# Sorting edge records in 32 groups on TensorE and scattering them in units of four, in a graph and experts kernel

## The diff under test

The second count, the rank and the degrees stage are replaced by one stage, `sort_edges`. The edges are cut in two halves of 16 blocks, 32 groups in all. In each group every tile's records begin at a multiple of four, so that a group has 7 x 128 units of four records. VectorE scans the hits as before; TensorE turns the places (26 matmuls of two columns a block), and one-hot products move the three words of each record to its place in SBUF (52 matmuls a block). The scatter writes units of four records, 7 indirect DMAs a group and 224 in all. The zero fill stands beside the sort, on ScalarE's queue. The degrees stand beside the first dispatch. A record has three words and not four; the second aggregation has 434 blocks and 482 steps, not 416 and 464.

```diff
+RUN = 4
+SORTS = HALVES * RANK_BLOCKS
+UNITS = -(-(RANK_LEN + TILES * (RUN - 1)) // (RUN * P))
+HIGH = UNITS * RUN
+FIELDS = 3
+BATCH = RANK_COLS // 2
+REC1_ROWS = SORTS * UNITS * RUN * P
+MOST1 = EDGES + SORTS * TILES * (RUN - 1)
+BLOCKS1 = -(-MOST1 // WIDTH)
+STEPS1 = MOST1 // WIDTH + TILES
...
-REC1 = 4
+REC1 = 3
...
-def rank(c, name, ids, consts, base, posrec, ident, pos_flat):
+def sort_edges(c, name, ids, consts, vals, sorted_, dest, tab, beside=None):
...
+            def count_runs(k):
                 u = k % 2
                 dve.wait_ge(loaded[k % B], 16 * HALVES * (k // B + 1))
+                if k >= 2:
+                    dve.wait_ge(placed, k - 1)
+                nc.vector.tensor_scalar(hit[:, u], ids_b[:, k % B], bucket[:, 0:1], None, ALU.is_equal).then_inc(hits, 1)
+                dve.wait_ge(hits, k + 1)
+                nc.vector.tensor_tensor_scan(run[:, u], unit[:], hit[:, u], 0.0, ALU.mult, ALU.add).then_inc(scanned, 1)
+                dve.wait_ge(scanned, k + 1)
+                nc.vector.tensor_scalar(runs_i[:, 0, k:k + 1], run[:, u, RANK_LEN - 1:RANK_LEN], float(RUN - 1), None, ALU.add).then_inc(numbered, 1)
+                dve.wait_ge(numbered, 3 * k + 1)
+                nc.vector.tensor_scalar(runs_i[:, 1, k:k + 1], runs_i[:, 0, k:k + 1], RUN.bit_length() - 1, None,
+                                        ALU.arith_shift_right).then_inc(numbered, 1)
+                dve.wait_ge(numbered, 3 * k + 2)
+                nc.vector.tensor_copy(runs[:, k:k + 1], runs_i[:, 1, k:k + 1]).then_inc(numbered, 1)
+            def put(k):
+                u = k % 2
+                dve.wait_ge(based, k + 1)
+                nc.vector.tensor_copy(first[:, k:k + 1], pu[u][:, 0:1])
+                nc.vector.tensor_scalar(before_first[:, k:k + 1], pu[u][:, 0:1], float(RUN), -1.0, ALU.mult, ALU.add).then_inc(based_kept, 1)
+                dve.wait_ge(based_kept, k + 1)
                 if k >= 1:
+                    dve.wait_ge(positioned, k)
+                nc.vector.scalar_tensor_tensor(place[:], run[:, u], before_first[:, k:k + 1], hit[:, u], ALU.add, ALU.mult).then_inc(placed, 1)
+            def split_positions(k):
+                dve.wait_ge(positioned, k + 1)
+                at = pp[k % 2][:, 0:HALVES * RANK_COLS].rearrange("p (c h) -> p h c", h=HALVES)
                 if k >= 1:
+                    dve.wait_ge(picked, k * 4)
+                nc.vector.tensor_copy(pos_i[:], at).then_inc(split, 1)
+                dve.wait_ge(split, 4 * k + 1)
+                nc.vector.tensor_scalar(part_i[:, 0], pos_i[:], RUN.bit_length() - 1, None, ALU.arith_shift_right)
+                nc.vector.tensor_scalar(part_i[:, 1], pos_i[:], (RUN * P).bit_length() - 1, None, ALU.arith_shift_right)
+                nc.vector.tensor_scalar(part_i[:, 2], pos_i[:], RUN - 1, None, ALU.bitwise_and).then_inc(split, 1)
+                dve.wait_ge(split, 4 * k + 2)
+                nc.vector.tensor_scalar(part_i[:, 3], part_i[:, 0], P - 1, None, ALU.bitwise_and)
+                nc.vector.tensor_copy(part[:], part_i[:, 1:3]).then_inc(split, 1)
+                dve.wait_ge(split, 4 * k + 3)
+                nc.vector.tensor_copy(lo[:], part_i[:, 3])
+                nc.vector.scalar_tensor_tensor(hi[:], part[:, 0], float(RUN), part[:, 1], ALU.mult, ALU.add).then_inc(split, 1)
+                dve.wait_ge(split, 4 * k + 4)
+            def pick(k):
+                for b in range(4):
+                    h, c0, n, v = b // 2, b % 2 * BATCH, k * 4 + b, b % 2
+                    if n >= 2:
+                        dve.wait_ge(multiplied, n - 1)
+                    cols = slice(c0, c0 + BATCH)
+                    nc.vector.tensor_tensor(pick_hi[:, v], node_ids[:, 0:HIGH].unsqueeze(1).broadcast_to([P, BATCH, HIGH]),
+                                            hi[:, h, cols].unsqueeze(2).broadcast_to([P, BATCH, HIGH]), ALU.is_equal).then_inc(weighted, 1)
+                    nc.vector.tensor_tensor(pick_lo[:, v], node_ids[:, 0:P].unsqueeze(1).broadcast_to([P, BATCH, P]),
+                                            lo[:, h, cols].unsqueeze(2).broadcast_to([P, BATCH, P]), ALU.is_equal)
+                    dve.wait_ge(weighted, n + 1)
+                    j = h * (COLS // HALVES) + k * RANK_COLS + c0
+                    nc.vector.tensor_tensor(moved[:, v], pick_hi[:, v].unsqueeze(2).broadcast_to([P, BATCH, FIELDS, HIGH]),
+                                            vals[:, :, j:j + BATCH].rearrange("p f c -> p c f").unsqueeze(3).broadcast_to([P, BATCH, FIELDS, HIGH]),
+                                            ALU.mult).then_inc(picked, 1)
+            for k in range(K + 2):
+                if k < K:
+                    count_runs(k)
+                if 1 <= k <= K:
+                    put(k - 1)
                 if k >= 2:
+                    split_positions(k - 2)
+                    pick(k - 2)
...
+            dve.wait_ge(based_kept, K)
+            dve.wait_ge(numbered, 3 * K)
+            then(nc.vector.tensor_tensor(end[:, 0], first[:], runs[:], ALU.add))
...
+            then(nc.vector.tensor_tensor(end[:, 5], end[:, 4], first[:], ALU.subtract))
+            dve.wait_ge(product, 2)
+            for h in range(HALVES):
+                last = nc.vector.tensor_scalar(leap[:, :, h], pu[1][:, 0:K], halves[:, h:h + 1], None, ALU.mult)
+            last.then_inc(leapt, 1)
+            for k in range(K + 1):
+                if k < K:
+                    if k >= 2:
+                        dve.wait_ge(sent, k - 1)
+                    nc.vector.tensor_scalar(ge[:, k % 2], node_ids[:, 0:UNITS * P], first[:, k:k + 1], None, ALU.is_ge).then_inc(reached, 1)
+                if k >= 1:
+                    dve.wait_ge(sent, k)
+                    at = pp[(k - 1) % 2][:, 0:UNITS * HALVES].rearrange("p (j h) -> p h j", h=HALVES)
+                    nc.vector.tensor_tensor(dest[:, :, k - 1], at, unit_of[:].unsqueeze(1).broadcast_to([P, HALVES, UNITS]),
+                                            ALU.add).then_inc(kept, 1)
+            dve.wait_ge(copied, SORTS)
+            nc.vector.tensor_copy(sorted_[:, :, :, 1], dst[:])
+            steps_of.rows(nc, dve, then, tot[:, 1:2], 8 - (RUN.bit_length() - 1), product, 3)
+            steps_of.table(nc, then)
         @block.tensor
         def _(pe):
+            for k in range(K + 2):
+                if k < K:
+                    pe.wait_ge(numbered, 3 * k + 3)
+                    if k >= 2:
+                        pe.wait_ge(based_kept, k - 1)
+                    nc.tensor.matmul(pu[k % 2][:, 0:1], consts["within"][:], runs[:, k:k + 1], start=True, stop=True).then_inc(based, 1)
+                if 1 <= k <= K:
+                    q = k - 1
+                    pe.wait_ge(placed, q + 1)
+                    if q >= 2:
+                        pe.wait_ge(split, 4 * (q - 2) + 1)
+                    for n in range(RANK_COLS):
+                        last = nc.tensor.matmul(pp[q % 2][:, n * HALVES:(n + 1) * HALVES], place[:, n * P:(n + 1) * P], halves[:], start=True, stop=True)
+                    last.then_inc(positioned, 1)
+                if k >= 2:
+                    q = k - 2
+                    for b in range(4):
+                        h, v = b // 2, b % 2
+                        pe.wait_ge(picked, q * 4 + b + 1)
+                        if v == 0 and q >= 1:
+                            pe.wait_ge(copied, (q - 1) * 2 + h + 1)
+                        for n in range(BATCH):
+                            last = nc.tensor.matmul(ps[h][:, 0:FIELDS * HIGH], pick_lo[:, v, n],
+                                                    moved[:, v, n].rearrange("p f q -> p (f q)"),
+                                                    start=v == 0 and n == 0, stop=v == 1 and n == BATCH - 1)
+                        last.then_inc(multiplied, 1)
...
+            pe.wait_ge(leapt, 1)
+            for k in range(K):
+                pe.wait_ge(reached, k + 1)
+                if k >= 2:
+                    pe.wait_ge(kept, k - 1)
+                for j in range(UNITS):
+                    last = nc.tensor.matmul(pp[k % 2][:, j * HALVES:(j + 1) * HALVES], ge[:, k % 2, j * P:(j + 1) * P], leap[:, k], start=True, stop=True)
+                last.then_inc(sent, 1)
+            pe.wait_ge(small_done, 8 + StepTable.BEFORE_PRODUCT)
+            steps_of.products(nc).then_inc(product, 1)
         @block.scalar
         def _(act):
+            for k in range(K):
+                for h in range(HALVES):
+                    act.wait_ge(multiplied, k * 4 + h * 2 + 2)
+                    n = h * K + k
+                    for f, to in enumerate((sorted_[:, n, :, 0].bitcast(FP32), dst[:, n], sorted_[:, n, :, 2].bitcast(FP32))):
+                        last = nc.scalar.activation(to, ps[h][:, f * HIGH:(f + 1) * HIGH], ACT.Copy)
+                    last.then_inc(copied, 1)
...
-class RecordScatter:
+class UnitScatter:
...
+        self.units = rec1.rearrange("(u r) w -> u (r w)", r=RUN)
```

(155 more changed lines are left out.)

348 lines of the change are left out of this document (191 added, 157 removed).

## What the kernel has to compute

```
x = x + gnn0(ln(x))     # e = edge_attr @ W_edge; agg = segment_sum(x[src] * e, dst); dense, relu, batch norm
x = x + ffn0(ln(x))     # top 2 of 8 experts, 256 -> 512 -> 256
x = x + gcn1(ln(x))     # below
x = x + ffn1(ln(x))     # top 1 of 8 experts, 256 -> 1024 -> 256

# gcn1, with self loops
deg = segment_sum(ew_sl, row_sl, num_segments=N)
dinv = jnp.where(deg > 0, jax.lax.rsqrt(deg), 0.0)
norm = dinv[row_sl] * ew_sl * dinv[col_sl]
h7 = jax.ops.segment_sum(xw[col_sl] * norm[:, None], row_sl, num_segments=N) + b   # row = src
```

## Baseline

| what | value |
|---|---|
| profiled execution | 5183.7 us, span 5181.9 us, mean granted clock 0.836 |
| PE, DVE, POOL busy | 3314.0, 2280.2, 2819.6 us |
| source count, VectorE (L858), xcount 16 | 58.8 us busy, 3679 ns each |
| rank, hit (L1101), xcount 16 | 17.4 us busy, 1087 ns each |
| degrees, three VectorE products (L1511, L1513, L1516), xcount 52 each | 118.9, 50.4, 50.7 us busy |
| degrees stage begins, by the first zero fill on GpSimd | 432.66 us |
| record scatter (L1451), xcount 832 | 903.7 us busy, 1086 ns each |
| expert dispatch (L1699), first of two, xcount 98 | 94.2 us busy |

### One profiled run, no edit

How to read it: one execution, slowest core, us unless ns; L and a number is a source line. 1 busy time by engine, 2 the same in 40 slices (tenths; PEclk the granted TensorE clock), 3 DMA queues, 4 the chain that set the end, 5 groups by cost and what they waited for, 6 DMA issues and landing times. The chain is left out here.

```text
span 5181.9 us, 76277 instructions
## 1 busy us (share of the span) xinstructions
PE 3314.0 (64%) x17759; PEld 2452.4 (47%) x17760; DVE 2280.2 (44%) x4824; ACT 575.2 (11%) x1772; POOL 2819.6 (54%) x2875
## 2 busy tenths in 40 slices
PE   0166814777777778514996006666666699928992
PEld 0015812444444445414995004444444499928992
DVE  5898915665656654421432234444444442120112
ACT  0030001000000003101331000000000043412330
POOL 0005876777777766666777757777777600030004
PEclk9978956999999999657998557777777799969996
DMA  6624005444444432453231363333333321151114
GB/s 168 145 68 169 1 2 151 134 134 134 134 134 135 134 100 56 120 191 92 71 71 43 106 196 106 106 107 106 107 106 107 102 89 55 48 170 40 36 36 156
DMA packets 507566, 540.13 MB, mean 104 GB/s; under 512 B 204310, under 2 KB 433799, under 8 KB 505927
## 3 DMA queue, kind: packets, MB, share of 16 engines
q0 software_dynamic: 120608, 258.52, 16.9%
q1 hardware_dynamic: 257373, 195.68, 14.4%
q10 hardware_dynamic: 129514, 85.10, 5.2%
HBM read 422.43 MB, written 116.55 MB: 104 GB/s over the span
## 5 line engine op out<-in xcount | busy, mean ns | idle before, releaser
L1304 PE MATMUL e_pa<-e_rows,e_pick 128*128 x1856 | 703.3, 530 | 637.3 <-DVE e_pick L1256 625.0
L1451 POOL DMA_INDIRECT rec<-sr_stage x832 | 903.7, 1086 | 287.8 <-issue 246.0
L1232 POOL DMA_INDIRECT e_rows<-y,e_rec x832 | 788.7, 948 | 292.7 <-issue 213.8
L1232 POOL DMA_INDIRECT e_rows<-xn,e_rec x832 | 792.3, 952 | 267.5 <-issue 230.2
L1304 PEld LDWEIGHTS e_pa<-e_rows,e_pick 128*128 128x128 f32 x1856 | 441.0, 259 | 899.4 <-issue 837.4
L1304 PE MATMUL e_pa<-e_msg,e_pick 128*128 128x256 f32 x1856 | 526.1, 406 | 239.9 <-DVE e_msg L1252 238.5
L1304 PEld LDWEIGHTS e_pa<-e_msg,e_pick 128*128 128x128 f32 x1856 | 315.8, 190 | 439.1 <-issue 354.6
L1256 DVE TENSOR_SCALAR e_pick<-node_ids,e_rec 128x128 f32 x928 | 285.1, 378 | 509.1 <-SPq L1195 458.2
L1798 PE MATMUL x_po<-w,x_ht 128*128 x1744 | 402.9, 379 | 0.0
L1248 DVE TENSOR_TENSOR e_pick<-node_ids,e_rec 128x256 f32 x464 | 196.9, 424 | 385.5 <-SPq L1195 314.6
L1293 PE MATMUL e_pe<-w_edge,e_attr 64*128 64x256 f32 x1856 | 327.7, 430 | 19.6 <-DMA e_attr<-in_attr_pairs 19.6
(11 more groups left out here) (237 smaller groups left out, 4672.7 us busy)
## 6 DMA issues: line engine op xcount, KB each, us to landing
e_attr<-in_attr_pairs ACTq DMA_DIRECT2D x464, 64.0 KB
x_x<-xs SPq DMA_DIRECT2D x162, 128.0 KB
ys<-x_y ACTq DMA_DIRECT2D x162, 128.0 KB
xs<-zeros SPq DMA_DIRECT2D x4, 3392.0 KB, 23.7
cd_ids<-ids_dst SPq DMA_DIRECT2D x32, 416.0 KB, 10.2
cs_ids<-ids_src SPq DMA_DIRECT2D x32, 416.0 KB, 10.0
rk_ids<-ids_src SPq DMA_DIRECT2D x32, 416.0 KB, 5.5
rec<-sr_stage POOLq DMA_INDIRECT x832, 2.1
```

Source lines behind the costliest of these rows:

```text
L1232: pool.indirect_dma_start(out=rows[:, u, k], out_offset=None, in_=table, in_offset=bass.IndirectOffsetOnAxis(ap=rb[:, u, k, row_word:row_w ...
L1304: last = nc.tensor.matmul(pa[u % 2][:, 0:D], pick[:, u, k], moving, start=k == 0, stop=k == PAIR - 1)
L1451: pool.indirect_dma_start(out=self.rec1, out_offset=bass.IndirectOffsetOnAxis(ap=stage[:, u, j, 0:1], axis=0), in_=stage[:, u, j, 1:1 + RE ...
```

## Measured

New time over old: 1.0061, so slower.

The kernel takes 5214.63 us (median of 3 runs, 5210.99 to 5214.8), against 5183.45 us before: ratio 1.0061, 95% interval 1.0038 to 1.0084. It is slower by 31 us, where 87 us less were forecast. The profiled execution has a span of 5212.8 us.

What follows compares the result with a forecast made beforehand. One engine was taken to bound each stage, VectorE the new sort; 5183 - 106 - 47 + 12 + 112 - 105 + 47 = 5096 us, range 5,030 to 5,185, with 0.87 for faster by over 0.2%.

Steps and rivals of the forecast that it cites:

- The sort is VectorE-bound: New sort stage: VectorE bounds it at 28.4 us a group, 454 for sixteen, 545 in all against 651 before, saving 106.
- the opening, the drain and the unit table: Sort stage outside its sixteen groups: with some waits on TensorE, these raise the estimate from 454 to 545 us.
- The rival named: Sort: VectorE and TensorE alternate over two buffered batches, adding some 16 x 8 us; near 5,240 us; slower overall given 0.09.
- The smaller scatter: Scatter falls from 832 to 224 DMAs: about 42 us saved after the first dense stage, 5 in the stage before.
- the experts' stage: Its matmuls end near 2,798 and it waits for the scatter to 2,904; that wait, 105 us, goes.
- The gate stage: It gets 70 DMAs instead of 48 and may grow by 12 us.
- The degrees beside the dispatch: Dispatch stage, about 132 us: 52 VectorE rounds at 4.2 us make it some 235 to 245, growing by 112.
- The padded records: Second aggregation: 36 more gathers at 0.95 us busy plus 0.35 idle add 47 us.

## Looking back

### Why the prediction was wrong

The forecast was 5,096 us and faster; the kernel takes 5214.63 us and is slower by 0.6%.

The main cause is that the new sort is bound by TensorE at its lower clock, 1.2 GHz, and not by VectorE. TensorE needs 33.7 us of matmuls in each of the sort's 16 blocks, and a block takes 38.7. With the place matmuls alone widened from 2 to 128 columns, which adds only useless work, the weight loads fell from 333 to 192 ns, a block to 30.7 us, the sort's stage from 696.2 to 557.8 us, and the kernel by 136.5 us to 5078.13 us, which is more than the whole miss of 118.

- **"The sort is VectorE-bound", at 28.4 us a group (one of the sort's 16 blocks): the step that failed.** VectorE's own durations were right (scan 7.1 us against 7.2, place 3.7 against 3.6, a batch of one-hot products 3.7 against 3.5). The other 13 are the difference of two misses: 16 blocks of 30.7 us are 37 us more than 16 of the forecast's 28.4, and the opening, the drain and the unit table took 67 us and not the 91 allowed. In the loop VectorE still waits 40.2 us for TensorE.
- **The rival named: that VectorE and TensorE take turns, as only two batches are buffered, with the kernel ending near 5,240 us.** Its time was near the measured one, its mechanism only a part. It did name the low clock, but took a batch of 13 matmuls for about 4 us, for which it gave no row; measured, it is 26 instructions and 5.6 us. With four buffers instead of two TensorE was always busy in the loop, a block took its 33.7 us, and the kernel 5152.52 us: the taking of turns is worth 62 us at this clock, and the loads stayed at 334 ns.
- **The smaller scatter was right in kind.** The stage after the first dense one and the dense one itself gave 58.2 us (47 forecast), and the experts' stage 107.6 (105): there the scatter had kept all other engines idle, and that wait is gone. The gate stage took 22.3 more, near twice the 12 forecast: VectorE's last instruction there starts at 2197.93 us and the last of its 70 scatter DMAs at 2212.08.
- **The degrees beside the dispatch were right in kind.** VectorE bounds that stage (216 us busy of 231.5); it grew by 86.8 us, forecast 112, since the dispatch had taken 144.7 us and not 132, and the stage now takes 231.5 and not 244.
- **The padded records were right.** The merge and the second aggregation grew by 51.3 us, forecast 47.
- **Not in the sum:** the first norm became 12.9 us shorter. No record scatters stand beside it now; before, their last DMA began at 850.21 us, when the last ScalarE copy of the norm had ended, at 847.84. That these are all of the 12.9 us was not isolated.

Put together, outside the sort the kernel became 13.9 us shorter (30.9 - 44.8, from the two spans), where the terms of the forecast made it 19 us longer (-47 + 12 + 112 - 105 + 47); that is 33 us better. The sort was 151 us worse. The difference is the miss of 118 us.

### What to carry to other kernels

Sum every engine that a new stage uses before one of them is called its bound, and count TensorE by instructions of the trace and their spacing, at both clocks, not by matmuls of the program. Where matmuls load 128 columns and stream few, look at the durations of the weight loads; if they are those of the low clock, try streaming more columns behind each load, first of all in the burst that follows a wait: here 126 useless columns in the 26 place matmuls of a block were worth 136 us, and widening only the 52 that follow them 53. A busy share near 100% and a clock column of 1.00 are no proof that TensorE runs at full speed.

### What the runs showed of the hardware that was not expected

- At equal clock, the spacing of fp32 matmul instructions behind full weight loads hardly depended on the stream, from 2 to 128 columns: 0.216 us with 2 and with 84 at the low clock, 0.21 with 128 there (14 in 3.0 us), and, once the clock was high, 0.109 us with 84 (54 in 5.9 us) and 0.114 with 128 (210 in 23.91 us).
- The clock fell in the waits of a block and rose again. With the place matmuls widened, TensorE waited 5.6 and 3.3 us in each block, with only the small product of the runs between; in two blocks that follow each other the granted clock read 0.85 over the first wait and 0.50 over the second, 0.50 in the first 3.0 us of the place matmuls, 0.84 over the next 4.9, and 1.00 in the products behind them.
- The granted clock printed at the start of a trace can be wrong. With only the last part of the sort widened, two neighbouring windows in it both read 1.00, with spacings of 0.21 and 0.11 us. The Trainium skill warns of this in "TensorE: Matmul & The Clock Gate", Part 1, under "Seeing it yourself": such events were observed to be unreliable. The trace agrees.
- The indirect DMAs of GpSimd took longer beside the degrees. The 98 of the first dispatch took 961 ns each alone and 1760 ns beside them (94.2 and 172.5 us busy). VectorE was busy for 216 us of this stage and TensorE for 194, and no run separates the two. It cost nothing here, since VectorE ended the stage.
